# Sharing one PSUM bank among all projections of a scan kernel, and a second among softplus, dt and LayerNorm

**Profile.** The page is one execution under the profiler, slowest core; times in us unless marked ns, Lnnn a source line. Parts: engine busy times, 40 slices in busy tenths (PEclk is TensorE's granted clock), DMA queues, the critical chain, the costliest instruction groups (busy, mean ns, idle before and its releaser), DMA issues. The chain is left out here.

```text
span 1749.1 us, 23844 instructions; the slowest of 8 cores (1729.6 to 1749.1 us)
## 1 busy us (share of the span) xinstructions
PE 1439.6 (82%) x7312; PEld 907.1 (52%) x7312; DVE 1496.4 (86%) x1766; ACT 1242.0 (71%) x3011; POOL 1348.0 (77%) x745
## 2 busy tenths in 40 slices
PE   1868987898798979998898789887998677748996
PEld 0335545555555555665555455554554454537773
DVE  6459999999999998988999899989998999974664
ACT  1367888688878986788778977897789767624431
POOL 0058999899999998888899988999999989950100
PEclk9879998999899988887999989998999887779999
DMA  7180118011721163013511361127112730120011
GB/s 233 49 245 27 43 37 260 31 49 37 190 101 41 44 167 111 26 67 116 157 37 37 117 179 43 37 87 211 42 37 68 212 100 19 49 78 17 18 56 41
DMA packets 40894, 153.67 MB, mean 88 GB/s; under 512 B 6629, under 2 KB 6853, under 8 KB 34366
## 3 DMA queue, kind: packets, MB, share of 16 engines
q1 hardware_dynamic: 40190, 149.00, 28.0%
q0 software_dynamic: 576, 3.15, 0.5%
HBM read 114.64 MB, written 35.13 MB: 86 GB/s over the span
## 5 line engine op out<-in xcount | busy, mean ns | idle before, releaser
L1074 POOL TENSOR_TENSOR dbx<-u,bb 128x1024 f32<-128x1024 f32 x384 | 903.5, 2365 | 7.1 <-issue 3.2
L683 ACT ACTIVATE p_da<-dt,neg_a 128x512 f32<-128x512 f32 x768 | 525.5, 688 | 15.0 <-DVE dt L909 5.3
L931 DVE TENSOR_TENSOR_SCAN h<-p_da,state_h,dbx 128x512 f32<-128x512 f32 x384 | 484.8, 1268 | 45.0 <-issue 23.2
L921 DVE TENSOR_TENSOR_SCAN p_da<-p_da,state_v,dbx 128x512 f32<-128x512 f32 x384 | 484.5, 1276 | 8.4 <-issue 6.7
L1085 POOL TENSOR_TENSOR h<-h,cc 128x512 f32<-128x512 f32 x240 | 306.3, 1276 | 105.8 <-ACT state_h L720 91.0
L1169 PE MATMUL p_g<-xs,win 128*128 128x512 f32 x576 | 281.6, 613 | 4.6 <-ACT xs L577 4.6
L1241 PEld LDWEIGHTS p_yt<-ident,hc_v 128*128 128x128 f32 x1536 | 204.3, 154 | 122.1 <-issue 91.6
L1241 PE MATMUL p_yt<-ident,hc_v 128*128 128x128 f32 x1536 | 257.0, 297 | 10.3 <-DVE hc_v L941 10.2
L941 DVE TENSOR_TENSOR hc_v<-cc,p_da 128x512 f32<-128x512 f32 x384 | 252.2, 666 | 2.0 <-PE p_yt L1241 1.0
L739 ACT ACTIVATE hct<-p_yt,ct 128x128 f32<-128x128 f32 x576 | 163.3, 369 | 13.2 <-PE p_yt L1280 13.2
L1280 PE MATMUL p_yt<-ident,h 128*128 128x128 f32 x576 | 95.9, 293 | 90.9 <-ACT hct L739 78.8
(11 more groups left out here) (166 smaller groups left out, 1895.5 us busy)
## 6 DMA issues: line engine op xcount, KB each, us to landing
bb<-bc_spill SPq DMA_DIRECT2D x32, 1024.0 KB, 15.4
cc<-bc_spill SPq DMA_DIRECT2D x16, 1024.0 KB, 12.8
xc_spill<-xc SPq DMA_DIRECT2D x24, 512.0 KB, 2.7
z_spill<-zt SPq DMA_DIRECT2D x24, 512.0 KB, 4.0
xj<-xc_spill SPq DMA_DIRECT2D x48, 256.0 KB, 4.3
zj<-z_spill SPq DMA_DIRECT2D x48, 256.0 KB, 2.8
xc<-in_x SPq DMA_DIRECT2D x9, 768.0 KB, 17.3
cc<-bc_spill SPq DMA_DIRECT2D x8, 768.0 KB, 18.1
```

Source lines behind the costliest of these rows:

```text
L683: nc.scalar.activation(p_da[ring_at(m, n) % RD][:], dt[:, d % 2, :], ACT.Exp, scale=neg_a[:, d, n:n + 1])\
L921: nc.vector.tensor_tensor_scan(psum, psum, dbx[:, e % RB, :], state_v[:, d, k:k + 1], ALU.mult, ALU.add).then_inc(s_scan, 1)
L931: nc.vector.tensor_tensor_scan(h[:, k, :], psum, dbx[:, e % RB, :], state_h[:, d, k:k + 1], ALU.mult, ALU.add).then_inc(s_scan, 1)
L1074: nc.gpsimd.tensor_tensor(dbx[:, (m * NS + n) % RB:(m * NS + n) % RB + PB, :], both, bb[:, n:n + PB, :], ALU.mult)\
```

**Old kernel.**

- median of 3 runs: 1760.96 us
- time of the profiled execution: 1750.84 us
- its span on the slowest core (core 2): 1749.1 us
- spans of the 8 cores: 1729.6 to 1749.1 us
- PE, TensorE matmuls, busy: 1439.6 us (82%)
- DVE, VectorE, busy: 1496.4 us (86%)
- ACT, ScalarE, busy: 1242.0 us (71%)
- POOL, GpSimd, busy: 1348.0 us (77%)
- mean granted TensorE clock, core 2: 0.918

**Reference program.**

```python
mu = mean(xs, -1); var = mean((xs - mu) ** 2, -1)
xn = (xs - mu) * rsqrt(var + 1e-05) * ln_w + ln_b
xb, z = split(xn @ in_proj_w.T)                   # 384 -> 2 x 768
xc = silu(causal_depthwise_conv4(xb) + conv_b)
dt, Bm, Cm = split(xc @ x_proj_w.T)               # 24, 16, 16
dt = softplus(dt @ dt_w.T + dt_b)                 # 24 -> 768
A = -exp(A_log)                                   # 768 x 16 states
# for each token t:
h = exp(dt_t * A) * h + (dt_t * x_t) * B_t        # 768 x 16
y_t = sum(h * C_t, over the 16 states)
# and then
y = (y + xc * D) * silu(z)
x = x + y @ out_proj_w.T
```

**Patch.** The two `p_g` banks become one bank `p_g` for the in-, convolution, x- and out-projections (the first chunk's in-projection still takes two by turns), and one bank `p_sp`. `p_sp` takes the dt projection (which was in `p_yt`), the softplus's square and sums (which were in the decay ring) and the LayerNorm's mean and variance. The decay ring has 16 turns again. The dt projection waits for the softplus before it instead of the gate. Abs in the softplus overwrites `yt_s`, so it waits for the transposes that read `yt_s`. The gate goes from turn 5 to turn 6. The in-projection takes three turns for each part: two steps in the first, the rest in the second, none in the third; LayerNorm, out-projection and residual have new turns too.

```diff
-OUT_BANK = (1, 1, 0)
-
-
-MEAN_AT, CENTRE_AT, SQUARE_AT = 0, (3, 7, 10), (3, 7, 8)
-VAR_AT, RSTD_AT, NORM_AT, LN_AFFINE_AT = 11, 10, (14, 15, 17), (15, 17, 18)
-OUT_AT, OUT_SLOTS, RESIDUAL_AT = (7, 12, 18), (3, 3, 1), (13, 17, 22)
-IN_AT, IN_SLOTS = (22, 41, 59), (18, 18, 19)
+
+
+MEAN_AT, CENTRE_AT, SQUARE_AT = 0, (2, 3, 4), (2, 3, 5)
+VAR_AT, RSTD_AT, NORM_AT, LN_AFFINE_AT = 12, 12, (15, 16, 18), (16, 17, 19)
+OUT_AT, OUT_SLOTS, RESIDUAL_AT = (8, 13, 18), (3, 3, 2), (12, 17, 21)
+IN_AT, IN_PACE = (23, 41, 59), 3
 COPY_LATER, SILU_LATER = 0, (9, 6, 3)
 X_AT, COPY_X_AT, TURN_C_AT, COPY_CT_AT, SCALE_AT = (78, 80, 81), 82, 85, 91, (86, 89, 94)
 
 
-COPY_Y_AT, TURN_AT, GATE_AT = 1, 4, 5
+COPY_Y_AT, TURN_AT, GATE_AT = 1, 4, 6
 DT_AT, SOFTPLUS_EXP_AT, SOFTPLUS_CLAMP_AT, SOFTPLUS_LOG_AT, DT_X_AT = 5, 5, 10, 7, 14
-SUM_AFTER = 11
-
-
-RING = NS + 1
-
-
-def ring_at(m, n):
-
-    return m * RING + n + (n > SUM_AFTER)
-
-
-def sum_at(m):
-
-    return m * RING + SUM_AFTER + 1
...
+SOFTPLUS_SQUARE_AT, SUM_AFTER = 8, 11
...
 def step_at(k, j):
 
-    third, before = k // 6, sum(steps_of(n) for n in range(k % 6)) + j
-    return IN_AT[third] + IN_SLOTS[third] * before // sum(steps_of(n) for n in range(6))
+    return IN_AT[k // 6] + IN_PACE * (k % 6) + j // 2
...
-LAST_OUT_AT = (9, 11)
+LAST_OUT_AT, LAST_OUT_1_AT = 9, (1, 2, 3, 6, 11)
...
-        p_g = [bank("p_g0"), bank("p_g1")]
-        rstd = p_g[0][:]
-        last_out = [p_g[1], p_g[0], p_yt[0]]
-        af_m, af_v = p_g[1][:, 0:1], p_g[1][:, 1:2]
+        p_g = bank("p_g")
+        p_sp = bank("p_sp")
+        rstd = p_sp[:]
+        last_out = [p_g, p_sp, p_yt[0]]
...
+        def in_bank(q, k):
+
+            return p_sp if q == 0 and k % 2 else p_g
...
             def softplus_exp(i, d):
 
@@ -630,8 +620,9 @@
                     act.wait_ge(s_dt, m)
                     act.wait_ge(s_u, m)
                     act.wait_ge(s_exp, m * NS)
-                nc.scalar.activation(sp_exp[:], p_yt[d % 2][:], ACT.Abs).then_inc(s_sex, 1)
-                nc.scalar.activation(dt[:, d % 2, :], p_yt[d % 2][:], ACT.Relu).then_inc(s_dtr, 1)
+                    act.wait_ge(s_yb, m + C_ONE)
+                nc.scalar.activation(sp_exp[:], p_sp[:], ACT.Abs).then_inc(s_sex, 1)
+                nc.scalar.activation(dt[:, d % 2, :], p_sp[:], ACT.Relu).then_inc(s_dtr, 1)
...
                 act.wait_ge(s_scl, m + 1)
-                bank_free(sum_at(m - 1))
-                nc.scalar.activation(p_da[sum_at(m - 1) % RD][:], sp_small[:], ACT.Square, scale=SERIES_SCALE,
+                nc.scalar.activation(p_sp[:], sp_small[:], ACT.Square, scale=SERIES_SCALE,
...
             def bank_free(at):
 
                 at -= RD
-                m, n = at // RING, at % RING
-                if n == SUM_AFTER + 1 and m == NCH * ND - 1:
-                    bank_free(at)
-                elif n == SUM_AFTER + 1:
-                    act.wait_ge(s_dt, m + 2)
-                elif at >= 0 and n - (n > SUM_AFTER) in BY_DVE:
-                    act.wait_ge(s_stv, m * NDV + BY_DVE.index(n - (n > SUM_AFTER)) + 1 + C_STV)
+                m, n = at // NS, at % NS
+                if at >= 0 and n in BY_DVE:
+                    act.wait_ge(s_stv, m * NDV + BY_DVE.index(n) + 1 + C_STV)
                 elif at >= 0:
-                    act.wait_ge(s_scan, m * NS + n - (n > SUM_AFTER) + 1 + C_SCAN)
+                    act.wait_ge(s_scan, m * NS + n + 1 + C_SCAN)
 
             def decay(i, d, n):
 
                 m = i * ND + d
                 if n == 0:
                     act.wait_ge(s_dt, m + 1)
-                bank_free(ring_at(m, n))
-                nc.scalar.activation(p_da[ring_at(m, n) % RD][:], dt[:, d % 2, :], ACT.Exp, scale=neg_a[:, d, n:n + 1])\
+                bank_free(m * NS + n)
+                nc.scalar.activation(p_da[(m * NS + n) % RD][:], dt[:, d % 2, :], ACT.Exp, scale=neg_a[:, d, n:n + 1])\
...
-                        refill(m, n + (n > SUM_AFTER) + RD)
-                        if n == SUM_AFTER:
-                            refill(m, SUM_AFTER + 1 + RD)
+                        refill(m * NS + n + RD)
+                        if n == SOFTPLUS_SQUARE_AT and after[0] < NCH:
+                            softplus_square(*after)
...
             def softplus_sum(i, d):
 
                 m = i * ND + d
-                p_sum = p_da[sum_at(m - 1) % RD][:]
+                p_sum = p_sp[:]
...
             def mean(q):
 
                 pe.wait_ge(s_lna, q * 11 + 3)
-                pe.wait_ge(s_iev, q * 18)
+                if q:
+                    pe.wait_ge(s_dt, q * ND - ND + 1)
                 for j in range(NJ):
-                    last = nc.tensor.matmul(p_g[0][:], mean_w[:], xs[:, j, :], start=j == 0, stop=j == NJ - 1)
+                    last = nc.tensor.matmul(p_sp[:], mean_w[:], xs[:, j, :], start=j == 0, stop=j == NJ - 1)
                 last.then_inc(s_lnm, 1)
 
             def variance(q):
 
                 pe.wait_ge(s_lna, q * 11 + 6)
+                if q:
+                    pe.wait_ge(s_dt, q * ND - ND + 2)
                 for j in range(NJ):
-                    last = nc.tensor.matmul(p_g[0][:], mean_w[:], squares[j], start=j == 0, stop=j == NJ - 1)
+                    last = nc.tensor.matmul(p_sp[:], mean_w[:], squares[j], start=j == 0, stop=j == NJ - 1)
...
                     if q == 0 and part >= 4:
                         pe.wait_ge(s_iev, k - 3)
-                    elif k >= 2:
-                        pe.wait_ge(s_iev, q * 18 + k - 1)
+                    elif q == 0 and k >= 2:
+                        pe.wait_ge(s_iev, k - 1)
+                    elif q > 0 and k == 0:
+                        pe.wait_ge(s_res, (q - 1) * NJ + NJ + C_RES)
                     elif q > 0:
-                        pe.wait_ge(s_res, (q - 1) * NJ + k + 2 + C_RES)
-                dst = p_g[1 - k % 2][:]
+                        pe.wait_ge(s_iev, q * 18 + k)
+                dst = in_bank(q, k)[:]
...
-                pe.wait_ge(s_gate, m + C_ONE)
-                nc.tensor.matmul(p_yt[d % 2][:], wdt[:, d * P:(d + 1) * P], xd[0:RANK + 1, :], start=True, stop=True)\
+                if m == 0:
+                    pe.wait_ge(s_iev, 18)
+                pe.wait_ge(s_dt, m)
+                if d == 1 and i + 1 < NCH:
+                    pe.wait_ge(s_lnd, i * 6 + 9)
+                if d == 2 and i + 1 < NCH:
+                    pe.wait_ge(s_lnd, i * 6 + 12)
+                nc.tensor.matmul(p_sp[:], wdt[:, d * P:(d + 1) * P], xd[0:RANK + 1, :], start=True, stop=True)\
...
                 elif t == 0 and j == 1:
                     pe.wait_ge(s_res, i * NJ + 1 + C_RES)
                 elif t == 0:
-                    pe.wait_ge(s_lnd, min(i * 6 + 12, NCH * 6))
-                last = nc.tensor.matmul(p_g[OUT_BANK[j]][:], wout[:, t, j, :], yg[:, t, :],
+                    pe.wait_ge(s_res, i * NJ + 2 + C_RES)
+                last = nc.tensor.matmul(p_g[:], wout[:, t, j, :], yg[:, t, :],
...
-                pe.wait_ge(s_dtr, m + 1)
...
-                if m + 1 < NCH * ND:
-                    pe.wait_ge(s_dtr, m + 2)
-                else:
-                    pe.wait_ge(s_gate, m + 1 + C_ONE)
+                pe.wait_ge(s_gate, m + 1 + C_ONE)
```

More of the change, by code:

```diff
@@ L304, in scan_layer @@
         p_yt = [bank("p_yt0"), bank("p_yt1")]
-        p_g = [bank("p_g0"), bank("p_g1")]
-        rstd = p_g[0][:]
-        last_out = [p_g[1], p_g[0], p_yt[0]]
-        af_m, af_v = p_g[1][:, 0:1], p_g[1][:, 1:2]
+        p_g = bank("p_g")
+        p_sp = bank("p_sp")
+        rstd = p_sp[:]
+        last_out = [p_g, p_sp, p_yt[0]]
+        af_m, af_v = p_g[:, 0:1], p_g[:, 1:2]
         s_w = sem("weights_loaded")
@@ L583, in copy_in @@
                 t = 2 * quad + part % 2
-                src = p_g[1 - k % 2]
+                src = in_bank(q, k)
                 act.wait_ge(s_im, q * 18 + k + 1)
@@ L622, in copy_xd @@
                 act.wait_ge(s_dtm, q * ND)
-                nc.scalar.activation(xd[:], p_g[1][0:64, :], ACT.Identity, bias=ident[0:64, RANK:RANK + 1]).then_inc(s_xd, 1)
+                nc.scalar.activation(xd[:], p_g[0:64, :], ACT.Identity, bias=ident[0:64, RANK:RANK + 1]).then_inc(s_xd, 1)
             def softplus_exp(i, d):
@@ L681, in decay, with refill @@
                     act.wait_ge(s_dt, m + 1)
-                bank_free(ring_at(m, n))
-                nc.scalar.activation(p_da[ring_at(m, n) % RD][:], dt[:, d % 2, :], ACT.Exp, scale=neg_a[:, d, n:n + 1])\
+                bank_free(m * NS + n)
+                nc.scalar.activation(p_da[(m * NS + n) % RD][:], dt[:, d % 2, :], ACT.Exp, scale=neg_a[:, d, n:n + 1])\
                     .then_inc(s_exp, 1)
-            def refill(m, at):
-                if at == SUM_AFTER + 1:
-                    if m + 1 < NCH * ND:
[L690 to L696, removed]
+            def refill(at):
+                if at < NCH * ND * NS:
+                    decay(at // (ND * NS), at // NS % ND, at % NS)
```

(26 more changed lines are left out.)

**Effect.** The kernel now needs 6.5% more time.

The changed kernel takes 1879.15 us (median of 4 runs, 1873.35 to 1923.11) beside 1762.59 us (1755.08 to 1771.19) for the kernel before on the same chip: a ratio of 1.0647, 95% interval 1.0584 to 1.071. It is slower, by 117 us. Some runs of every kernel have one die slowed; medians and ranges hold all runs, ratios only the undisturbed ones, where a kernel has two of these and no ratio both times are given instead, and where the profiled execution had a slowed die its chunk times are those of the other die, cores 4 to 7.

A forecast was written before the change was run, and what follows sets the result against it. VectorE was taken to set the pace, busy 1198.5 of 1300 us. Hiding 38 us at the gate and 8 before decays gave 46, or 50 over the loop; less two fifths, about 30 us: 1731 us, range 1703 to 1768.

The forecast's parts named there:

- What the one bank costs: In-projection on TensorE: each of 126 parts waits for its copy by ScalarE, 0.67 us each, 84 us in all.
- worst case: Half of TensorE's 84 us of copy waits reaches VectorE and eats the gain: about 1775 us; chance of slower 0.16.
- 30 us of gain: Whole loop: 50 us saved over 48 gates, less two fifths for GpSimd's limit and projections waiting for the bank's copy.
- free third turn: In-projection: the empty third turn of each part was said to speak against copy waits making the kernel slower.
- The gate a turn later: VectorE at the gate: a ready scan of 1.29 us goes ahead, 30 times, hiding 38 of 50.6 us of waits.
- The softplus set free of the gate: ScalarE before the softplus: the dt projection no longer waits for the gate, so most of 50.9 us idle goes.
- Decays one bank further ahead: VectorE's scans waiting for ScalarE's decays: the ring without the softplus saves some 8 of 17.0 us.
- the busy times would stay: All engines in the loop: no work is added or removed, so busy times stay, VectorE's at 1198.5 of 1300 us.

**Why the prediction was wrong.**

The forecast was 1731 us, faster; the change made the kernel 117 us slower, 1762.59 to 1879.15 (ratio 1.0647, interval 1.0584 to 1.071). The main cause is the single bank for the projections: put alone onto the kernel with the new turns, it lengthens each of the seven chunks that prepare a next one by 10.1 us (184.6 to 194.7 on the same four cores), 71 us of the 117. The new turns of the in-projection alone make 4.8 us a chunk, 34 us, and the rest of the change some 12 us.

- **What the one bank costs: the step that failed.** The forecast priced each of 126 copies at its own length, 0.67 us, together 84 us, let half of that reach VectorE in its worst case, which it put at about 1775 us, and said that a part's free third turn speaks against it. (1775 is 42 us less the 30 us of gain; with the gain eaten as well, as the forecast words it, the sum would be 1803 us, and still too low.) But the price of a wait is how late the engine that ends it comes, not how long its instruction lasts. ScalarE works in its own order, and in that order the copy stood behind a silu block of 4.6 us (two activations between two table loads). TensorE then stood for up to 5.1 us with all state transposes behind it, 133 us in the loop in sum, and behind a wait of 5.12 us its granted clock was 0.57 for some 4 us. With two banks it had gone on into the other one. Moving nothing but the copy ahead of the block in its turn took 5.5 us off each chunk (197.0 to 191.5; ratio to before 1.0501). Nor did the free turn hide the waits without a block: with no copy behind a block, TensorE still waited 80 us in 72 waits, and the kernel took 1798.91 us, a ratio of 1.0324. The Trainium skill, "PSUM — Partial Sum Buffer", "Summary: rules for kernel authors", advises a different bank for reading PSUM while a matmul runs. The trace agrees: with one bank the matmul waits out the read and all that stands before it, 5.12 us in the case timed here.

- **What the forecast did not look at: where the silu blocks went.** The in-projection's new turns carried them from turns 64 and 80 to 63 and 78, across the first turn of a tile, where ScalarE copies state 0 and so lets GpSimd go on. GpSimd's waits for such copies were 99.2 us with the new turns and two banks and 83.4 with the blocks put back, and 173.0 and 131.3 us in the changed kernel; the greater part of the rise came with the one bank (99.2 to 162.4 us). VectorE, out of `dbx`, waited up to 5.4 us where 0.8 had been the longest. With the new turns and two banks these waits of VectorE, which the profile gives no releaser, were 58.9 us; with the blocks put back by one constant they were 16.4, and the chunk went from 184.8 to 181.9 us. In the changed kernel the same constant took 7.2 us off a chunk (1812.76 and 1823.90 us in two runs). The effects of the block's place and of the bank overlap: both corrections together give 9.0 us, not 12.7. For the block itself, the Trainium skill, "ScalarE: Activation LUTs", "What ACT_TABLE_LOAD costs", gives 1283 ns for the load and about 1380 ns of drain more for each switch. The trace agrees on the 1.28 us, but the block with two loads and activations of 1.06 and 1.04 us lasts 4.6 us from end to end, so no drain of that size shows in it; the measurement decides.

- **The gate a turn later: shorter waits there, longer ones behind.** The forecast put the gate (VectorE's product with the finished sum) a turn later and hid 38 of its 50.6 us of waits; they ended at 41.3 us. Added on top of one bank and the new turns, the rest of the change cut them from 73.3 to 40.5 us, 33 us, and in the last chunk, where no in-projection runs, the kernel gained 4.9 us (170.6 to 165.7). No run moved the gate alone, so neither gain is shown to be its own. But in the other chunks the waits of VectorE for ScalarE's decays and for the square of the softplus grew from 35.3 to 70.6 us. The gate had not been the end of a chain but one of several places where VectorE met TensorE and ScalarE, both already late; ahead by one wait, it met the next.

- **The softplus set free of the gate: it did not come.** Most of ScalarE's 50.9 us before the softplus was to go; 40.7 us stayed. The dt projection no longer waits for the gate, but it stands in TensorE's order behind the transposes back and the steps of the in-projection, and these were late. In tile 5 of the fourth chunk the transposes back, the gate and the dt projection follow one another like this (core 2):

```profile
836.03 1.47 PE L1248 MATMUL p_yt<-ident,hct 128*128 128x128 f32 x12
...
837.34 1.88 PE L1149 MATMUL p_g<-xb,cdiag 128*128 128x512 f32 x4
...
837.54 0.69 DVE L861 TENSOR_TENSOR yg<-zj,p_yt 128x512 f32<-128x512 f32 x1 [0.98 <-PE p_yt L1248]
...
839.06 0.60 PE L1232 MATMUL p_yt<-ident,hc_v 128*128 128x128 f32 x4
...
839.59 1.12 PE L1179 MATMUL p_sp<-xd,wdt 25*128 25x512 f32 x2
...
840.74 0.60 ACT L624 ACTIVATE yt_s<-p_sp 128x512 f32<-128x512 f32 x1 [2.62 <-PE p_sp L1179]
...
849.47 0.70 DVE L881 SCALAR_TENSOR_TENSOR p_sp<-p_sp,sp_small 128x512 f32<-128x512 f32 x1 [1.88 <-ACT p_sp L643]
```

  The gate is served at 837.5, but convolution steps of 1.88 us and the transposes of a state stand between it and the dt projection, and the softplus that starts at 840.74 ends in a wait of 1.88 us before its sum.

- **Decays one bank further ahead: also missed.** 8 of 17.0 us of VectorE's waits for decays were to go. They rose, from 18.0 us before all scans to 26.2 + 15.5 = 41.7 us on the slowest core. With one bank and the new turns they were 23.7 us on core 2, and the rest of the change, the freed ring with it, took them to 40.1. That a free bank is no help when ScalarE itself is behind fits this, but no run changed the ring alone.

- **That the busy times would stay was right**: VectorE is busy 1200.8 us in its stretch of the loop, and 1198.5 before; TensorE 1117.3 and 1102.1. It is the order of waits that changed.

What stays open: how the 1.9 us a chunk that the new turns cost with the silu blocks in their old places divide between the bursts and the start one turn later, and how much of the one bank's last 6.1 us a chunk comes from the bank and how much from the rest of the change, since that comparison contains both; and which part of the rest of the change shortened the gate's waits and which lengthened those for ScalarE.

**What to carry to other kernels.**

Before merging two buffers between in-order engines, price the wait by what stands in the consumer's program ahead of the instruction that frees the buffer (here a 4.6 us silu block, not the 0.67 us copy), and ask what stands behind the wait in the producer's program. When a schedule's constants are changed, list every piece whose turn hangs on them, and check the long ones against the short instructions that other engines wait for: here silu blocks one and two turns earlier cost some 3 us a chunk with two banks and 7 with one, and the one bank itself 10. An idle time of 50 us before one instruction is a gain only if the next meeting of the same engines is not due just behind it; look for the second-latest chain before counting it.

**What the runs showed that was not expected.**

A stall can pass through three engines and arrive with no name: ScalarE's block held the copy of a state's single column (0.20 us), GpSimd stood for 5.45 us, and VectorE's scan for 5.36 us under "issue", since GpSimd's next products were by then its normal work. A longest wait that jumps from 0.8 to 5.4 us in such a line is the sign. And the order of two pieces within two turns of ScalarE, with the same instructions, took 5.5 us off each of seven chunks of 197.0 us; the ratio to the kernel before went from 1.0647 to 1.0501, with intervals that overlap.
